# State scan of a decoder: elementwise products issued by VectorE instead of GpSimd, and input rows stored 65 words apart instead of 64

## The chip, the cores and the metric

The kernel runs on one core of one Trainium2 chip. The metric is the device time of one launch in microseconds (us). VectorE is called DVE in the profile, ScalarE ACT, GpSimd POOL, TensorE PE, and SyncE SP. The whole program is a decoder with twelve sublayers that follow one another; the change touches only one stage of the first sublayer, the state scan.

## The reference, cut to what matters

The first sublayer computes, for every batch and head, a 16 by 16 state that is carried over 1024 tokens. All tensors are float32.

```python
def step(wkv, x):
    d, a, knt, rk, vt, rt = x
    tmp = jnp.einsum('bhj,bhjk->bhk', a * knt, wkv)
    wkv = d[..., None] * wkv - knt[..., None] * tmp[:, :, None, :] + vt[..., None] * rk[:, :, None, :]
    return (wkv, jnp.einsum('bhij,bhj->bhi', wkv, rt))
wkv0 = jnp.zeros((B, H, N, N), queries.dtype)
_, out_t = jax.lax.scan(step, wkv0, xs)
```

With 2 batches, 16 heads and N = 16, there are 32 states of 16 by 16. The product `vt * rk` does not depend on the state, and the reading of the state with `rt` does not feed back into it; only the rest is sequential over tokens.

## The kernel before

The scan is the function `state_scan`. The 128 partitions hold 32 (batch, head) pairs times KG = 4 groups of the index k, so that one partition holds KD = 4 values of k times D = 16 values of j: 64 numbers of state. The 1024 tokens are cut into NSC = 16 chunks of SC = 64 tokens. Everything that belongs to a chunk has two buffers, `u` = 0 or 1.

The inputs of a chunk come by DMA from rows in DRAM, issued by SP (lines 3441 to 3444). `jin` holds decay, akn, kn and v, each as 16 rows (j) of 64 tokens; `kin` holds rk and r, each as 4 rows (k) of 64 tokens. One token of `jin` is therefore read as 16 words, each one row of 64 words (256 bytes) behind the one before.

For every chunk GpSimd makes two sets of products: `make_add` (line 3471) multiplies v by rk for all 64 tokens and writes `add`, four instructions of 128 x 1024 elements, one for each k; its first operand walks `jin` across the rows. `make_read` (line 3480) multiplies the states `hist` by r and writes `read`, again four instructions of 128 x 1024. In GpSimd's loop the products `add` of chunk n+1 stand ahead of the products `read` of chunk n, each behind its waits: `add` waits for the loads of its chunk and for chunk n-1's states to be finished, `read` for the states of its own chunk.

VectorE does the sequential part, 64 steps of six instructions per chunk, each on 128 x 64 elements: two products with the state (lines 3534 and 3535, both read `jin` across its rows), a sum over j (3537), the addition of `add` (3539), a product with kn (3541, reads `jin` across its rows), and the subtraction that writes the new state into `hist` (3543). The instructions of a step wait for each other through the semaphore `step`. VectorE's loop runs 8 times over two chunks.

TensorE sums `read` over partitions with a matrix of ones and zeros (line 3502), ScalarE copies the sums out of PSUM (line 3514), and SP stores them to DRAM. A load of chunk n+2 is issued by SP behind the store of chunk n. A `Signal` is a semaphore that starts with a credit, so that `wait(n)` with n at or below zero passes at once.

Of the kernel before, what the change touches and what calls it, by code (L numbers as in the profile page):

```python
# [11 lines left out]
ALU = mybir.AluOpType  # L12
# [3 lines left out]
P = 128  # L16
# [7 lines left out]
H, D = 16, 16  # L24
# [3 lines left out]
ds = bass.ds  # L28
# [3270 lines left out]
SC = 64  # L3299
NSC = T // SC  # L3300
KG = P // BH
KD = D // KG
# [90 lines left out]
def state_scan(k, rows, out_rows):  # L3393
# [9 lines left out]
    by_k = [rows[n].rearrange("(s k) t -> s k t", k=D) for n in ("rk", "r")]  # L3403
    outs = out_rows.rearrange("(s j) t -> s j t", j=D)
    with k.sublayer("L0s") as (sb, sem):
        jin = sb("jin", [P, 2, 4, D, SC])
        kin = sb("kin", [P, 2, 2, KD, SC])
        add = sb("add", [P, 2, SC, KD, D])
        hist = sb("hist", [P, 2, SC, KD, D])
        read = sb("read", [P, SC, KD, D])  # L3410
        t_a, t_b, t_c, t_d = (sb(f"t{n}", [P, KD, D]) for n in range(4))
        t_s = sb("ts", [P, KD])
        pick = sb("pick", [P, BH])
        out = sb("out", [BH, 2, D, SC])
        step = sem("step")
        landed = [Signal(sem(f"landed{u}")) for u in range(2)]
        pick_landed = sem("pick_landed")
        add_ready, hist_ready, read_ready, sum_ready, out_ready = (
            Signal(sem(n)) for n in ("add_ready", "hist_ready", "read_ready", "sum_ready", "out_ready"))
        stored = Signal(sem("stored"), credit=32)  # L3420
        LOADS = 6 * KG
        HALF = 512 // D
        NH = SC // HALF
        state0 = hist[:, 1, SC - 1]

        with nc.Block() as block:
            @block.sync
            def _(sp):
                sp.dma_start(pick[:], k.inp["c_bh"]).then_inc(pick_landed, 16)
                for s in (*landed, stored):  # L3430
                    s.start(sp)

                def load(i, u):

                    n = i * 2 + u
                    hist_ready.wait(sp, n - 1)
                    read_ready.wait(sp, n - 1)
                    add_ready.wait(sp, n - 1)
                    for g in range(KG):
                        p = slice(g * BH, (g + 1) * BH)  # L3440
                        for a, src in enumerate(by_j):
                            sp.dma_start(jin[p, u, a], src[:, :, ds(n * SC, SC)]).then_inc(landed[u].sem, 16)
                        for a, src in enumerate(by_k):
                            sp.dma_start(kin[p, u, a], src[:, g * KD:(g + 1) * KD, ds(n * SC, SC)]).then_inc(landed[u].sem, 16)

                def store(i, u):
                    n = i * 2 + u
                    out_ready.wait(sp, (n + 1) * NH)
                    sp.dma_start(outs[:, :, ds(n * SC, SC)], out[:, u]).then_inc(stored.sem, 16)

                load(0, 0)
                load(0, 1)
                with sp.Fori(0, NSC // 2 - 1) as i:
                    for u in range(2):
                        store(i, u)
                        load(i + 1, u)
                for u in range(2):
                    store(NSC // 2 - 1, u)
                stored.wait(sp, 16 * NSC)

            @block.gpsimd
            def _(pool):
                add_ready.start(pool)
                read_ready.start(pool)

                def make_add(i, u):
                    n = i * 2 + u
                    landed[u].wait(pool, (i + 1) * 16 * LOADS)
                    hist_ready.wait(pool, n - 1)
                    for c in range(KD):  # L3470
                        a = pool.tensor_tensor(add[:, u, :, c, :], jin[:, u, 3].rearrange("p j t -> p t j"),  # L3471
                                               kin[:, u, 0, c, :].unsqueeze(2).broadcast_to([P, SC, D]), ALU.mult)
                    a.then_inc(add_ready.sem, 1)

                def make_read(i, u):
                    n = i * 2 + u
                    hist_ready.wait(pool, n + 1)
                    sum_ready.wait(pool, n * NH)
                    for c in range(KD):
                        a = pool.tensor_tensor(read[:, :, c, :], hist[:, u, :, c, :], kin[:, u, 1, c, :].unsqueeze(2).broadcast_to([P, SC, D]), ALU.mult)  # L3480
                    a.then_inc(read_ready.sem, 1)

                make_add(0, 0)
                with pool.Fori(0, NSC // 2 - 1) as i:
                    make_add(i, 1)
                    make_read(i, 0)
                    make_add(i + 1, 0)
                    make_read(i, 1)
                make_add(NSC // 2 - 1, 1)
                make_read(NSC // 2 - 1, 0)  # L3490
                make_read(NSC // 2 - 1, 1)

            @block.tensor
            def _(pe):
                sum_ready.start(pe)
                pe.wait_ge(pick_landed, 16)
                with pe.Fori(0, NSC) as n:
                    read_ready.wait(pe, n + 1)
                    for half in range(NH):
                        out_ready.wait(pe, n * NH + half + 1 - NH)  # L3500
                        for c in range(KD):
                            mm = pe.matmul(k.ps[half][:BH, :], pick[:], read[:, ts(half, HALF), c, :], start=c == 0, stop=c == KD - 1)  # L3502
                        mm.then_inc(sum_ready.sem, 1)

            @block.scalar
            def _(act):
                out_ready.start(act)
                with act.Fori(0, NSC // 2) as i:
                    for u in range(2):
                        n = i * 2 + u  # L3510
                        stored.wait(act, (n - 1) * 16)
                        for half in range(NH):
                            sum_ready.wait(act, n * NH + half + 1)
                            act.activation(out[:, u, :, ts(half, HALF)], k.ps[half][:BH, :].rearrange("s (t j) -> s j t", j=D), ACT.Copy).then_inc(out_ready.sem, 1)  # L3514

            @block.vector
            def _(dve):
                hist_ready.start(dve)
                dve.memset(state0, 0.0).then_inc(step, 1)
                dve.wait_ge(step, 1)  # L3520
                with dve.Fori(0, NSC // 2) as i:
                    for u in range(2):
                        n = i * 2 + u
                        dve.sem_clear(step)
                        landed[u].wait(dve, (i + 1) * 16 * LOADS)
                        add_ready.wait(dve, n + 1)
                        read_ready.wait(dve, n - 1)
                        done = 0
                        for t in range(SC):
                            prev = hist[:, u, t - 1] if t else hist[:, 1 - u, SC - 1]  # L3530
                            row = lambda a: jin[:, u, a, :, t].unsqueeze(1).broadcast_to([P, KD, D])
                            if t:
                                dve.wait_ge(step, done)
                            dve.tensor_tensor(t_a[:], prev, row(1), ALU.mult).then_inc(step, 1)  # L3534
                            dve.tensor_tensor(t_b[:], prev, row(0), ALU.mult).then_inc(step, 1)  # L3535
                            dve.wait_ge(step, done + 1)
                            dve.tensor_reduce(t_s[:], t_a[:], AX.X, ALU.add).then_inc(step, 1)  # L3537
                            dve.wait_ge(step, done + 2)
                            dve.tensor_tensor(t_c[:], t_b[:], add[:, u, t], ALU.add).then_inc(step, 1)  # L3539
                            dve.wait_ge(step, done + 3)  # L3540
                            dve.tensor_tensor(t_d[:], row(2), t_s[:].unsqueeze(2).broadcast_to([P, KD, D]), ALU.mult).then_inc(step, 1)  # L3541
                            dve.wait_ge(step, done + 5)
                            last = dve.tensor_tensor(hist[:, u, t], t_c[:], t_d[:], ALU.subtract)  # L3543
                            last.then_inc(step, 1)
                            done += 6
                        dve.wait_ge(step, done)
                        dve.sem_inc(hist_ready.sem, 1)  # L3547


def rwkv(k):  # L3550
# [165 lines left out]
```

## Time and profile before

| | us |
|---|---|
| median of 3 runs | 5993.31 (5990.27 to 5995.56) |
| the profiled execution | 5992.27 |
| its span, first to last instruction | 5990.5 |
| busy: PE / DVE / ACT / POOL | 3481.3 / 3151.1 / 1158.0 / 595.6 |

The profile cuts the span into 40 slices of 150 us each and gives the busy share of each engine in tenths. The state scan lies in slices 4 to 13 (about 438 to 1891 us from the start): there DVE stands at 9 in nearly every slice and PE at 0 or 1. Of the chain of waits that ended last the page shows only the last few per cent of the span, all in the last sublayer, so it says nothing on the scan. The rows below are read from the timeline (instructions in order of time), from the groups of instructions by line (busy time, mean duration, idle time ahead of them and who ended it), and from the view of one line.

### The profile page before, as it was taken

Reading aid. Unit: us, or ns where it says so; the run is one execution under the profiler, and the core shown is the slowest. Engines: PE = TensorE matmul, PEld = TensorE weight load, DVE = VectorE, ACT = ScalarE, POOL = GpSimd, SP = SyncE. Lnnn points to the kernel's source line nnn. Section 1 sums busy time; section 2 is a strip of 40 time slices with the busy share of each in tenths; the row PEclk is TensorE's granted clock in tenths of the full one; section 3 lists DMA queues with packets and bytes.
Section 4 is the critical chain, followed back from the end, with each engine's and each line's share of the span. In section 5 each row is a group of like instructions: output and inputs, shape, how many; then the busy total and the mean of one; then the engine's idle time right before and its main releaser. Section 6 shows DMA issues by size and latency. Waiting matters only on the chain. (4 is left out here: it accounts for less than half of the span.)

```text
span 5990.5 us, 63850 instructions
## 1 busy us (share of the span) xinstructions
PE 3481.3 (58%) x20012; PEld 2249.4 (38%) x20012; DVE 3151.1 (53%) x10041; ACT 1158.0 (19%) x3167; POOL 595.6 (10%) x372
## 2 busy tenths in 40 slices
PE   3640101101102693998668878447789585677997
PEld 1220000000000362887268855225445363453555
DVE  1219999999996372112346557776210003664562
ACT  1100000000000270222210017442111011241551
POOL 0001122112111002001121400000000112000000
PEclk8875555555556796999766668759689797788999
DMA  1020101111110002443000000000000132000000
GB/s 60 32 75 20 34 17 34 30 21 34 25 25 16 15 2 114 175 175 144 23 8 0 7 10 4 19 0 8 6 36 0 44 130 63 1 13 2 1 1 30
DMA packets 233710, 217.79 MB, mean 36 GB/s; under 512 B 179144, under 2 KB 213529, under 8 KB 228954
## 3 DMA queue, kind: packets, MB, share of 16 engines
q1 hardware_dynamic: 219226, 114.86, 7.0%
q0 software_dynamic: 14208, 99.63, 4.7%
q8 instruction: 126, 2.06, 0.1%
q14 instruction: 150, 1.23, 0.1%
HBM read 171.45 MB, written 42.99 MB: 36 GB/s over the span
## 5 line engine op out<-in xcount | busy, mean ns | idle before, releaser
L3502 PE MATMUL psum<-L0s_read,L0s_pick 128*32 128x512 f32 x256 | 149.5, 751 | 1335.8 <-POOL L0s_read L3480 1335.8
L3502 PEld LDWEIGHTS psum<-L0s_read,L0s_pick 128*32 128x32 f32 x256 | 32.8, 134 | 1452.4 <-issue 1452.4
L3534 DVE TENSOR_TENSOR L0s_t<-L0s_hist,L0s_jin 128x64 f32<-128x64 f32 x1024 | 314.1, 307 | 91.1 <-POOL L0s_add L3471 28.0
L3535 DVE TENSOR_TENSOR L0s_t<-L0s_hist,L0s_jin 128x64 f32<-128x64 f32 x1024 | 318.2, 311 | 0.0
L3514 ACT ACTIVATE L0s_out<-psum 32x512 f32<-32x512 f32 x32 | 18.8, 587 | 1508.0 <-PE psum L3502 1508.0
L2612 PE MATMUL psum<-L0f_xc,L0f_w 128*128 128x256 f32 x1344 | 299.3, 381 | 7.8 <-DMA L0f_w<-in_L_ffn_experts,L0f_experts 7.8
L3541 DVE TENSOR_TENSOR L0s_t<-L0s_jin,L0s_ts 128x64 f32<-128x64 f32 x1024 | 298.4, 291 | 0.0
L3543 DVE TENSOR_TENSOR L0s_hist<-L0s_t 128x64 f32<-128x64 f32 x1024 | 254.2, 248 | 35.2
L3539 DVE TENSOR_TENSOR L0s_t<-L0s_t,L0s_add 128x64 f32<-128x64 f32 x1024 | 271.8, 265 | 0.0
L2612 PEld LDWEIGHTS psum<-L0f_xc,L0f_w 128*128 128x128 f32 x1344 | 254.7, 191 | 41.9 <-issue 8.2
L2654 DVE TENSOR_TENSOR L0f_inner_h<-psum,L0f_gated 128x256 f32<-128x256 f32 x168 | 71.3, 424 | 363.8 <-ACT L0f_gated L2632 363.7
L3471 POOL TENSOR_TENSOR L0s_add<-L0s_jin,L0s_kin 128x1024 f32<-128x1024 f32 x64 | 158.1, 2499 | 848.5 <-DMA L0s_kin<-L0a_rows_r 848.5
L3191 PE MATMUL psum<-L1a_pick,L1a_qk 128*128 128x8 f32 x1088 | 208.5, 337 | 47.9 <-POOL L1a_qk L3170 47.9
L3191 PEld LDWEIGHTS psum<-L1a_pick,L1a_qk 128*128 128x128 f32 x1088 | 207.2, 300 | 49.6 <-DMA L1a_spread<-in_c_spread 48.2
L2793 PE MATMUL psum<-L2r_h,L2r_w 128*128 128x512 f32 x512 | 220.8, 593 | 3.1 <-ACT L2r_h L2814 3.1
L3537 DVE TENSOR_REDUCE L0s_ts<-L0s_t 128x4 f32<-128x64 f32 x1024 | 216.7, 212 | 0.0
L3210 PE MATMUL psum<-L1a_attnT,L1a_spread 128*128 128x128 f32 (+1 forms) x1088 | 172.1, 328 | 45.1 <-DVE L1a_pv L3283 23.5
L3480 POOL TENSOR_TENSOR L0s_read<-L0s_hist,L0s_kin 128x1024 f32<-128x1024 f32 x64 | 121.9, 1934 | 761.6 <-DVEq L3547 761.6
L2821 DVE COPY L2f_logits<-psum 128x32 f32 x4 | 0.8, 192 | 354.0 <-PE psum L2801 354.0
L3170 POOL TENSOR_TENSOR L1a_qk<-L1a_qs,L1a_ks 128x2176 f32<-128x2176 f32 x32 | 143.5, 4506 | 435.4 <-SPq L3160 277.3
L3210 PEld LDWEIGHTS psum<-L1a_attnT,L1a_spread 128*128 128x128 f32 (+1 forms) x1088 | 162.2, 237 | 59.4 <-DVE L1a_pv L3283 26.6
L274 PE MATMUL psum<-ident,xr 128*128 128x128 f32 x352 | 90.9, 352 | 154.8 <-DVE xr L239 99.1
(813 smaller groups left out, 7528.8 us busy)
## 6 DMA issues: line engine op xcount, KB each, us to landing
L2f_w<-in_L_ffn_eW POOLq DMA_DIRECT2D x16, 1024.0 KB, 8.5
L0s_jin<-L0a_rows_decay SPq DMA_DIRECT2D x64, 128.0 KB, 3.0
L0s_jin<-L0a_rows_akn SPq DMA_DIRECT2D x64, 128.0 KB, 3.2
L0s_jin<-L0a_rows_kn SPq DMA_DIRECT2D x64, 128.0 KB, 3.4
L0s_jin<-L0a_rows_v SPq DMA_DIRECT2D x64, 128.0 KB, 3.3
L0f_slot_rows<-L0f_slots_zero SPq DMA_DIRECT2D x6, 1024.0 KB, 8.7
L0f_x<-L0f_slot_rows SPq DMA_DIRECT2D x24, 256.0 KB, 9.4
L0f_out_rows<-L0f_y SPq DMA_DIRECT2D x24, 256.0 KB, 9.5
```

Of the source, the lines that this page charges most:

```text
L2612: mm = pe.matmul(k.ps[m % 4][:, ts(half, ST)], v[:, u, c, ts(m, P)], xc[:, u, c, :], start=c == 0, stop=c == CH - 1)
L2793: mm = pe.matmul(k.ps[m % 4], w2[:, c, ts(m, P)], h1[:, c, :], start=c == 0, stop=c == MH8 - 1)
L3191: mm = pe.matmul(s_banks[u][:, t, ts(c, HC)], qk[:, u, c, t, :], pick[:], start=True, stop=True)
L3210: mm = pe.matmul(k.ps[1 + n % 4][:, ts(t % 4, P)], spread[:rows, c, t % 8, :], attnT[:rows, t // 8, :], start=True, stop=True)
L3471: a = pool.tensor_tensor(add[:, u, :, c, :], jin[:, u, 3].rearrange("p j t -> p t j"), kin[:, u, 0, c, :].unsqueeze(2).broadcast_to([P, SC ...
L3502: mm = pe.matmul(k.ps[half][:BH, :], pick[:], read[:, ts(half, HALF), c, :], start=c == 0, stop=c == KD - 1)
L3534: dve.tensor_tensor(t_a[:], prev, row(1), ALU.mult).then_inc(step, 1)
L3535: dve.tensor_tensor(t_b[:], prev, row(0), ALU.mult).then_inc(step, 1)
L3537: dve.tensor_reduce(t_s[:], t_a[:], AX.X, ALU.add).then_inc(step, 1)
L3539: dve.tensor_tensor(t_c[:], t_b[:], add[:, u, t], ALU.add).then_inc(step, 1)
L3541: dve.tensor_tensor(t_d[:], row(2), t_s[:].unsqueeze(2).broadcast_to([P, KD, D]), ALU.mult).then_inc(step, 1)
L3543: last = dve.tensor_tensor(hist[:, u, t], t_c[:], t_d[:], ALU.subtract)
```

## The change

GpSimd's block is removed. VectorE's block gets the two functions: `make_add` is called at the head of each chunk, right ahead of its 64 steps, and `make_read` right behind them. The rows of `jin` are 65 words apart in memory, of which 64 are loaded and used. ScalarE's wait for a stored output buffer asks for one more store than before.

```diff
-        jin = sb("jin", [P, 2, 4, D, SC])
+        jin = sb("jin", [P, 2, 4, D, SC + 1])
...
-                            sp.dma_start(jin[p, u, a], src[:, :, ds(n * SC, SC)]).then_inc(landed[u].sem, 16)
+                            sp.dma_start(jin[p, u, a, :, 0:SC], src[:, :, ds(n * SC, SC)]).then_inc(landed[u].sem, 16)
...
-            @block.gpsimd
-            def _(pool):
...
-                make_add(0, 0)
-                with pool.Fori(0, NSC // 2 - 1) as i:
-                    make_add(i, 1)
-                    make_read(i, 0)
-                    make_add(i + 1, 0)
-                    make_read(i, 1)
...
-                        stored.wait(act, (n - 1) * 16)
+                        stored.wait(act, n * 16)
...
             def _(dve):
-                hist_ready.start(dve)
+                for x in (hist_ready, add_ready, read_ready):
+                    x.start(dve)
+
+                def make_add(u):
+                    for c in range(KD):
+                        a = dve.tensor_tensor(add[:, u, :, c, :], jin[:, u, 3, :, 0:SC].rearrange("p j t -> p t j"),
+                                              kin[:, u, 0, c, :].unsqueeze(2).broadcast_to([P, SC, D]), ALU.mult)
+                    a.then_inc(add_ready.sem, 1)
+
+                def make_read(n, u):
+                    hist_ready.wait(dve, n + 1)
+                    sum_ready.wait(dve, n * NH)
+                    for c in range(KD):
+                        a = dve.tensor_tensor(read[:, :, c, :], hist[:, u, :, c, :], kin[:, u, 1, c, :].unsqueeze(2).broadcast_to([P, SC, D]), ALU.mult)
+                    a.then_inc(read_ready.sem, 1)
...
                         landed[u].wait(dve, (i + 1) * 16 * LOADS)
+                        make_add(u)
                         add_ready.wait(dve, n + 1)
-                        read_ready.wait(dve, n - 1)
...
                         dve.sem_inc(hist_ready.sem, 1)
+                        make_read(n, u)
```

The order in which the instructions stand on VectorE, between the first and the second chunk of its loop body, before (L3543 is the last subtraction of a chunk, L3534 the first product of the next, ISA and REGISTER_ALU are semaphore and register instructions):

```order
567 L3541 TENSOR_TENSOR L0s_t<-L0s_jin,L0s_ts 128x64
568 L3543 TENSOR_TENSOR L0s_hist<-L0s_t 128x64
569 L3524 ISA
570 L87 REGISTER_ALU x2
571 L3534 TENSOR_TENSOR L0s_t<-L0s_hist,L0s_jin 128x64
572 L3535 TENSOR_TENSOR L0s_t<-L0s_hist,L0s_jin 128x64
```

The same place of VectorE after the change (L3525 is the last subtraction of a chunk, L3499 is `make_read`, L3491 `make_add`, L3516 the first product of the next chunk):

```order
568 L3523 TENSOR_TENSOR L0s_t<-L0s_jin,L0s_ts 128x64
569 L3525 TENSOR_TENSOR L0s_hist<-L0s_t 128x64
570 L87 ISA
571 L3499 TENSOR_TENSOR L0s_read<-L0s_hist,L0s_kin 128x64x16 x4
572 L3506 ISA
573 L3491 TENSOR_TENSOR L0s_add<-L0s_jin,L0s_kin 128x64x16 x4
574 L87 REGISTER_ALU
575 L3516 TENSOR_TENSOR L0s_t<-L0s_hist,L0s_jin 128x64
```

Eight products of 128 x 1024 now stand between the last instruction of one chunk and the first of the next. At the end of VectorE's loop body, where the branch back to its head stands (COMPARE_AND_BRANCH), the order is now:

```order
960 L3499 TENSOR_TENSOR L0s_read<-L0s_hist,L0s_kin 128x64x16 x4
961 L3503 REGISTER_ALU
962 L3503 COMPARE_AND_BRANCH
963 L3426 UNCONDITIONAL_BRANCH
964 L3065 UNCONDITIONAL_BRANCH
```

The four `read` products stand ahead of the branch; the `add` products of the next chunk stand behind it, at the head of the loop. On GpSimd, before, the loop of products stood like this:

```order
12 L3471 TENSOR_TENSOR L0s_add<-L0s_jin,L0s_kin 128x64x16 x4
13 L87 REGISTER_ALU
14 L87 ISA
15 L3480 TENSOR_TENSOR L0s_read<-L0s_hist,L0s_kin 128x64x16 x4
16 L87 ISA x2
17 L3471 TENSOR_TENSOR L0s_add<-L0s_jin,L0s_kin 128x64x16 x4
18 L87 REGISTER_ALU
19 L87 ISA
20 L3480 TENSOR_TENSOR L0s_read<-L0s_hist,L0s_kin 128x64x16 x4
21 L3484 REGISTER_ALU
22 L3484 COMPARE_AND_BRANCH
```

None of these is left on GpSimd. What SP issues is the same, in the same order.

## Rows read from the trace of the kernel before

**Rows 1.** The page's slices: busy tenths of DVE and POOL in 40 slices
```profile
DVE  1219999999996372112346557776210003664562
POOL 0001122112111002001121400000000112000000
```

**Rows 2.** Groups by line: count, busy us, mean ns, idle us before and its releaser
```profile
L3535 DVE TENSOR_TENSOR L0s_t<-L0s_hist,L0s_jin 128x64 f32<-128x64 f32 x1024 | 318.2, 311 | 0.0
...
L3502 PE MATMUL psum<-L0s_read,L0s_pick 128*32 128x512 f32 x256 | 149.5, 751 | 1335.8 <-POOL L0s_read L3480 1335.8
...
L3471 POOL TENSOR_TENSOR L0s_add<-L0s_jin,L0s_kin 128x1024 f32<-128x1024 f32 x64 | 158.1, 2499 | 848.5 <-DMA L0s_kin<-L0a_rows_r 848.5
...
L3480 POOL TENSOR_TENSOR L0s_read<-L0s_hist,L0s_kin 128x1024 f32<-128x1024 f32 x64 | 121.9, 1934 | 761.6 <-DVEq L3547 761.6
```

**Rows 3.** Timeline, GpSimd alone: start us, length us, merged bursts of four products
```profile
438.29 9.80 POOL L3471 TENSOR_TENSOR L0s_add<-L0s_jin,L0s_kin 128x1024 f32<-128x1024 f32 x4 [437.82 <-DMA L0s_kin<-L0a_rows_r]
...
531.94 7.62 POOL L3480 TENSOR_TENSOR L0s_read<-L0s_hist,L0s_kin 128x1024 f32<-128x1024 f32 x4 [68.67 <-DVEq L3547]
568.63 9.92 POOL L3471 TENSOR_TENSOR L0s_add<-L0s_jin,L0s_kin 128x1024 f32<-128x1024 f32 x4 [29.07 <-DMA L0s_kin<-L0a_rows_r]
...
1801.39 7.62 POOL L3480 TENSOR_TENSOR L0s_read<-L0s_hist,L0s_kin 128x1024 f32<-128x1024 f32 x4 [44.54 <-DVEq L3547]
1882.99 7.56 POOL L3480 TENSOR_TENSOR L0s_read<-L0s_hist,L0s_kin 128x1024 f32<-128x1024 f32 x4 [73.97 <-DVEq L3547]
```

**Rows 4.** Timeline of VectorE: one undisturbed step, and the eighteenth behind it
```profile
1000.38 0.27 DVE L3534 TENSOR_TENSOR L0s_t<-L0s_hist,L0s_jin 128x64 f32<-128x64 f32 x1
...
1000.57 0.26 DVE L3535 TENSOR_TENSOR L0s_t<-L0s_hist,L0s_jin 128x64 f32<-128x64 f32 x1
1000.74 0.21 DVE L3537 TENSOR_REDUCE L0s_ts<-L0s_t 128x4 f32<-128x64 f32 x1
...
1000.87 0.21 DVE L3539 TENSOR_TENSOR L0s_t<-L0s_t,L0s_add 128x64 f32<-128x64 f32 x1
1001.00 0.25 DVE L3541 TENSOR_TENSOR L0s_t<-L0s_jin,L0s_ts 128x64 f32<-128x64 f32 x1
...
1001.29 0.23 DVE L3543 TENSOR_TENSOR L0s_hist<-L0s_t 128x64 f32<-128x64 f32 x1
...
1021.36 0.27 DVE L3534 TENSOR_TENSOR L0s_t<-L0s_hist,L0s_jin 128x64 f32<-128x64 f32 x1
```

**Rows 5.** Timeline of VectorE at a chunk's start, and around a burst of `add`
```profile
532.13 1.86 DVE L3534 TENSOR_TENSOR L0s_t<-L0s_hist,L0s_jin 128x64 f32<-128x64 f32 x1 [0.41 <-DVE L0s_hist L3543]
...
539.94 0.27 DVE L3534 TENSOR_TENSOR L0s_t<-L0s_hist,L0s_jin 128x64 f32<-128x64 f32 x1
...
567.99 0.27 DVE L3534 TENSOR_TENSOR L0s_t<-L0s_hist,L0s_jin 128x64 f32<-128x64 f32 x1
...
579.10 0.27 DVE L3534 TENSOR_TENSOR L0s_t<-L0s_hist,L0s_jin 128x64 f32<-128x64 f32 x1
```

**Rows 6.** Timeline of VectorE: first instruction behind its loop's branch back
```profile
625.76 0.61 DVE L3534 TENSOR_TENSOR L0s_t<-L0s_hist,L0s_jin 128x64 f32<-128x64 f32 x1 [3.55 <-DMA L0a_rows_v<-L0a_v]
```

**Rows 7.** View of one line: duration ns min/median/max of lines 3539 and 3541
```profile
L3539 DVE TENSOR_TENSOR L0s_t<-L0s_t,L0s_add x1024: 206/214/2387, 448.7 to 1882.2; 128x64 f32<-128x64 f32 x171
L3541 DVE TENSOR_TENSOR L0s_t<-L0s_jin,L0s_ts x1024: 244/251/2518, 448.8 to 1882.3; 128x64 f32<-128x64 f32 x171
```

**Rows 8.** Groups by line and shape, VectorE, other sublayers: busy us, mean ns
```profile
L3287 DVE TENSOR_REDUCE L1a_qT<-L1a_pv 128x2176 f32 x24 | 93.6, 3901 | 3.7 <-DVE L1a_pv L3283 1.9
...
L1571 DVE TENSOR_TENSOR L3a_a_prob<-L3a_a_prob,L3a_band 128x1024 f32<-128x1024 f32 x56 | 65.4, 1208 | 17.7 <-ACT L3a_a_prob L1551 17.7
...
L3265 DVE TENSOR_REDUCE L1a_top<-L1a_s 128x16 f32<-128x272 f32 x16 | 9.7, 609 | 0.5
...
L1749 DVE TENSOR_REDUCE L1f_mean_part<-L1f_w 128x1 f32<-128x2048 f32 x2 | 4.5, 2282 | 12.8 <-PEq L70 12.8
...
L3604 DVE TENSOR_TENSOR L0a_r<-L0a_r,L0a_z 128x4096 f32<-128x4096 f32 x1 | 4.4, 4426 | 18.5 <-PEq L70 18.5
```

In rows 8, line 3287 sums 17 numbers that lie 128 words apart, 128 times over; line 3265 takes the largest of 17 numbers that lie 16 words apart, 16 times over. The other three read their operands word after word.

More of the change, by code:

```diff
@@ L3459, in _ @@
                 stored.wait(sp, 16 * NSC)
-            @block.gpsimd
-            def _(pool):
[L3463 to L3481, printed above, removed]
-                make_add(0, 0)
-                with pool.Fori(0, NSC // 2 - 1) as i:
-                    make_add(i, 1)
-                    make_read(i, 0)
-                    make_add(i + 1, 0)
-                    make_read(i, 1)
-                make_add(NSC // 2 - 1, 1)
-                make_read(NSC // 2 - 1, 0)
-                make_read(NSC // 2 - 1, 1)
             @block.tensor
```

## The prediction

> **What bounds the kernel now.** I read the slices first: in the stretch of the scan, slices 4 to 13, VectorE stands at 9 in nearly every slice [rows 1]. The groups by line say why the others wait: TensorE's matmuls of the scan are busy for 149.5 us and idle for 1335.8 us, waiting for `read` [rows 2], and GpSimd waits for loads or for VectorE's finished chunk. So the scan is VectorE's chain of 1024 steps, and its length is what counts. It runs from 438.29, where GpSimd starts the first `add`, to 1882.99 + 7.56 = 1890.55, where the last `read` ends [rows 3]: 1452.3 us of the 5990.5 us span. All else in the program stays as it is, so only this stretch is recalculated. The profiled execution took 5992.27 us, 1.8 us more than its span, and the median of the runs is 5993.31, 0.02% away; I take them as the same.
>
> The next view is VectorE's timeline. An undisturbed step: eighteen of them lie between 1000.38 and 1021.36 [rows 4], so one is 20.98 / 18 = 1.1656 us and 64 of them are 74.6 us. The chunks in the middle are longer than that: fourteen lie between the `read` bursts at 531.94 and at 1801.39 [rows 3], which gives 1269.45 / 14 = 90.7 us each. So 16.1 us of each chunk are not steps. The timeline shows where they go. At 532.13 GpSimd's four `read` products have just begun, and line 3534, otherwise 0.27 us long, takes 1.86 us; the next step begins only at 539.94 [rows 4, 5]. This is 7.8 us in place of 1.17, so the `read` burst costs 6.6 us, beside a gap of 0.41 us at the chunk's boundary. From 567.99 to 579.10 two steps take 11.11 us in place of 2.33, and GpSimd's `add` burst lies exactly there, 568.63 to 578.55 [rows 3, 5]: it costs 8.8 us. 6.6 + 8.8 + 0.4 is 15.8 of the 16.1. Each GpSimd product stops one VectorE instruction with two operands in SBUF for about its own length. What looks like parallel work costs VectorE 15.4 us for 17.5 us of GpSimd's. The trade is therefore not "free work moved onto the critical engine": its price today is almost its full length.
>
> **The change part by part.**
>
> *Products gone from GpSimd.* The 15.4 us per chunk of stopped VectorE instructions go. The steps go back to 74.6 us a chunk.
>
> *`read` products on VectorE.* Four of 1024 elements per chunk. Both tensors are read in runs of 16 consecutive words; the factor r is one word repeated 16 times. The nearest row is line 1571, a product of the same size read word after word: 1208 ns [rows 8]. Back to back, VectorE's instructions overlap a little: line 3535 starts 0.19 us after line 3534, which lasts 0.27 [rows 4], so 0.08 us less per instruction. I take 1.13 us each, 4.5 us per chunk. Bounds: 1.13 below, and above the price of operands read across rows (next item, 1.83).
>
> *`add` products on VectorE.* Four of 1024 elements, but v is read across the rows of `jin`, a new place every word. What that costs is seen in line 3287, whose 2176 words lie 128 words apart: 3901 ns; and in line 3265, 272 words that lie 16 apart: 609 ns [rows 8]. Words in sequence cost (4426 - 1208) / (4096 - 1024) = 1.05 ns each and a fixed 135 ns; the reduction of line 1749 fits this too, 135 + 2048 x 1.05 = 2280 against 2282 [rows 8]. With the same fixed part, line 3287 pays (3901 - 135) / 2176 = 1.73 ns a word and line 3265 pays (609 - 135) / 272 = 1.74. In the scan itself line 3541, which reads `jin` across the rows, has a median of 251 ns and line 3539, which does not, 214 [rows 7]: 37 ns more for 64 words, 0.6 ns a word. So 135 + 1024 x 1.73 = 1.91 us, less the overlap 1.83 us; by line 3541 it would be 1.72. I take 1.83, as two lines with a size near this one agree; 7.3 us per chunk. Bounds: 1.13 if the new spacing removes the penalty, 2.45 if VectorE takes as long as GpSimd does (9.80 / 4, rows 3).
>
> *Handing over.* The boundary gap of 0.41 us [rows 5] stays. VectorE now waits for its own `add` before the first step (about 0.1 us, the overlap that is lost) and for its own count of finished chunks before `read` (GpSimd began 0.2 us behind it). Together 0.6 us per chunk.
>
> *The branch back.* Behind the loop's branch VectorE starts 3.55 us late, against 0.41 at the other boundary [rows 5, 6]; there are 7 such branches. Before, GpSimd's `read` burst ran in that gap (the step that follows is stopped for less), so it was covered. Now the four `read` products stand ahead of the branch and can cover it only if VectorE's sequencer runs ahead of them. No row shows how far it does. Price: 0 if all is covered, 7 x 3.14 = 22 us if none is. I take 5 us, since 4.5 us of products stand there and the stall is 3.1.
> The Trainium skill, "Runtime: NRT & Kernel Launch", section "Instruction fetch mechanics", says that a taken branch to code outside the window forces a fetch before execution can go on; read strictly this puts the stall behind whatever is queued. The trace agrees that a stall is there (3.55 us), and no run here shows yet how much of it is hidden. By that rule without any run-ahead the sum below would be 5954.
>
> *Rows 65 words apart.* Lines 3534, 3535 and 3541 read `jin` across its rows, and so does `add`. The change of spacing helps only if the penalty comes from the particular distance of 64. The rows speak against it: at 16 words and at 128 words the price per word is the same, 1.73 [rows 8], and line 3541 at 64 words pays 0.6 ns more than in sequence, near the 0.7 that 1.73 - 1.05 makes. All three distances are multiples of 16, though, so an odd one is not excluded. I take nothing. If the penalty vanished altogether: the starts of 3535 and 3537 would come at 0.13 spacing, as between 3537, 3539 and 3541, in place of 0.19 and 0.17, which is 0.10 us, and 3541 would be 0.04 us shorter [rows 4, 7]: 0.14 x 1024 = 143 us, and 64 `add` products x 0.70 = 45 us, 188 us in all.
> The Trainium skill, "SBUF — State Buffer", section "Door 1: The DMA port swizzle (why `[64,N]` ≈ `[32,N]`)", says that consecutive accesses stay at full rate within a 16-byte line and that each access crossing to a new line pays. By it 65 words pay as 64 do, the penalty stays, and the sum is 5937; by the idea that only the distance of 64 is bad the sum is 5749. The trace so far agrees with the rule, in that 16, 64 and 128 words all pay.
>
> *Loads, stores, ScalarE.* The loads are issued as before, behind the store of a chunk. GpSimd could start `add` at 568.63, 37 us into a chunk of 90 us, because its data had landed [rows 3]; VectorE needs the same data only at the chunk's end, so some 50 us of steps cover them. ScalarE's stricter wait asks for the store of the chunk before, which ended most of a chunk ago. Both cost nothing; the first load, exposed today, stays exposed.
>
> **The sum.** A chunk: 74.6 + 7.3 + 4.5 + 0.6 = 87.0 us. Sixteen, with the first `add` and the last `read` counted in, are 1392, and with 5 us for the branches 1397 us, against 1452.3. The gain is 55 us: 5992.3 - 55 = 5937 us. From the small unknowns alone (`add` at 1.72: -7; branches 0 or 22: -5, +17) it lies between 5920 and 5960.
>
> **The rivals.**
>
> *The spacing matters.* Full removal of the penalty gives 5937 - 188 = 5749, half of it about 5843. For it: every distance that the trace shows is a multiple of 16 words. Against: the price is the same at three such distances, and small shifts of 4 bytes leave each word in another place of memory than the last all the same.
>
> *VectorE takes GpSimd's time for the products (slower).* Place: the eight products of each chunk, now wholly on the path. If they cost there what they cost on GpSimd, 9.8 and 7.6 us, a chunk is 74.6 + 17.4 + 0.6 = 92.6, sixteen and the branches 1487, and the kernel takes 6027. It decides from where the eight products exceed (1452.3 - 5) / 16 - 75.2 = 15.3 us per chunk, 1.9 us each; I have 11.8 together. Against it: GpSimd takes 1.9 to 2.5 us for 1024 elements, where VectorE takes 1.2 in sequence [rows 2, 8].
>
> *The gain is eaten.* `read` costs the price of crossing too (+0.70 x 64 = 45 us), since its runs are only 16 words long and 64 words apart, and the branches' 3.1 us are all exposed (+17): 5999. For it: no product with such runs is in rows; against it: GpSimd does `read` 0.57 us faster than `add` [rows 2], so the runs are cheap for it.
>
> **How the numbers follow.** Forecast 0.70; the spacing matters 0.16, half of that in full and half in part; the gain is eaten 0.08; VectorE as slow as GpSimd 0.06. The range from 5800 to 5975 leaves out the full removal (0.08), the slow case (0.06) and most of the third (0.04). A change below 0.2%, 12 us, can hardly be told from none. Faster by more: 0.70 + 0.16 = 0.86. Within: 0.06, slower 0.08, from the last two.
>
> **What would show it.** GpSimd has no row in the scan. Lines 3534 to 3543 lose their long maxima (2.4 us) and their means fall to the medians (3539 to 214, 3541 to 251). `add` on VectorE has a mean near 1.9 us and `read` near 1.2, 64 each. Chunks are 87 us apart. The clean step is still 1.17 us; 1.03 would mean that the spacing acts. Idle time at the branch back: near 0 if it is covered. The prediction is wrong if `read` is above 1.5 us, if the step moves, or if the first instructions of a chunk wait for loads.

## The result, and the profile after

The changed kernel takes 5960.66 us (median of 4 runs, 5951.93 to 5965.28) against 5992.93 us before (4 runs, 5990.27 to 5995.56): a ratio of 0.9944, with a 95% interval from 0.9927 to 0.9962. It is faster, by 32 us; the forecast was 55. The profiled execution took 5965.28 us, its span 5963.4.

First the groups of instructions of the changed kernel, by line and shape (count, busy us, mean ns, idle us before and who ended it). Lines 3516 and 3517 are the two products with the state, 3521 the addition of `add`, 3523 the product with kn, 3491 and 3499 the products `add` and `read`:

```profile
L3516 DVE TENSOR_TENSOR L0s_t<-L0s_hist,L0s_jin 128x64 f32<-128x64 f32 x1024 | 278.9, 272 | 35.2
L3517 DVE TENSOR_TENSOR L0s_t<-L0s_hist,L0s_jin 128x64 f32<-128x64 f32 x1024 | 271.8, 265 | 0.0
L3523 DVE TENSOR_TENSOR L0s_t<-L0s_jin,L0s_ts 128x64 f32<-128x64 f32 x1024 | 264.4, 258 | 0.0
...
L3521 DVE TENSOR_TENSOR L0s_t<-L0s_t,L0s_add 128x64 f32<-128x64 f32 x1024 | 220.8, 216 | 0.0
...
L3470 PE MATMUL psum<-L0s_read,L0s_pick 128*32 128x512 f32 x256 | 148.2, 745 | 1296.6 <-DVE L0s_read L3499 1296.6
L3491 DVE TENSOR_TENSOR L0s_add<-L0s_jin,L0s_kin 128x1024 f32<-128x1024 f32 x64 | 122.5, 1976 | 17.8 <-DMA L0s_kin<-L0a_rows_r 17.8
L3499 DVE TENSOR_TENSOR L0s_read<-L0s_hist,L0s_kin 128x1024 f32<-128x1024 f32 x64 | 74.1, 1220 | 4.1 <-DVEq L3529 4.1
```

The view of one line gives the shortest, median and longest duration (ns) and the first and last start (us), to be set beside [rows 7]:

```profile
L3521 DVE TENSOR_TENSOR L0s_t<-L0s_t,L0s_add x1024: 207/216/222, 450.5 to 1849.2; 128x64 f32<-128x64 f32 x171
L3523 DVE TENSOR_TENSOR L0s_t<-L0s_jin,L0s_ts x1024: 253/258/268, 450.6 to 1849.4; 128x64 f32<-128x64 f32 x171
L3499 DVE TENSOR_TENSOR L0s_read<-L0s_hist,L0s_kin x64: 1218/1219/1225, 526.0 to 1853.5; 128x1024 f32<-128x1024 f32 x64
```

The addition of `add` took up to 2387 ns before [rows 7] and now never more than 222, and line 3517 has a mean of 265 ns where it was 311 [rows 2]: the stopped instructions are gone. But line 3523, which reads the inputs across their rows, has a median of 258 where it was 251; the line that does not read them, 3521, stands at 216 against 214. `read` costs 1.22 us each, `add` 1.98.

Then the timeline of VectorE around the branch back of its loop, on the changed kernel (start us, length us):

```profile
613.78 0.22 DVE L3525 TENSOR_TENSOR L0s_hist<-L0s_t 128x64 f32<-128x64 f32 x1
614.27 4.63 DVE L3499 TENSOR_TENSOR L0s_read<-L0s_hist,L0s_kin 128x1024 f32<-128x1024 f32 x4 [0.27 <-DVEq L3529]
618.82 7.67 DVE L3491 TENSOR_TENSOR L0s_add<-L0s_jin,L0s_kin 128x1024 f32<-128x1024 f32 x4
626.52 0.27 DVE L3516 TENSOR_TENSOR L0s_t<-L0s_hist,L0s_jin 128x64 f32<-128x64 f32 x1
```

The branch stands between the `read` burst and the `add` burst, and there is no idle time ahead of `add`: the 3.55 us of [rows 6] are covered in full. The eight products fill the boundary from 614.27 to 626.52, 12.2 us.

The starts of the first and the last `read` product give the length of a chunk: 525.99 and 1853.5, less three spacings of 1.14 inside the last burst, divided by 15, is 88.3 us. An undisturbed step is (525.51 - 514.86) / 9 = 1.183 us, where it was 1.166 [rows 4]:

```profile
514.86 0.23 DVE L3525 TENSOR_TENSOR L0s_hist<-L0s_t 128x64 f32<-128x64 f32 x1
...
525.51 0.22 DVE L3525 TENSOR_TENSOR L0s_hist<-L0s_t 128x64 f32<-128x64 f32 x1
```

So 88.3 is 64 x 1.183 = 75.7, plus 4.6 for `read`, 7.7 for `add`, and 0.3 for handing over.

From the first product at 442.29 to the end of the last `read` at 1853.5 + 1.2 the scan takes 1412.4 us, 39.9 less than the 1452.3 of before. The whole span gains only 27.1. The first product starts 4.0 us later than before (438.29 in [rows 3]), and from the scan's last store to the end of the span the changed kernel takes 4098.6 us against 4089.4 before, although that code is the same. In the profiles of all twelve kernels this last stretch lies between 4079 and 4099 us, in no order that the edits explain. So some 20 us of the total are not set by the scan at all, and in what follows the length of a chunk says more than a few us of total time.

### The profile page after: what moved, and what is told of

Same layout as the page of the kernel before. It is cut to its first block and busy times, and to the rows that moved or that the text cites. A ratio compares the mean times of both kernels' runs of the same rounds, so it can differ in the third digit from the quotient of the medians.

```text
span 5963.4 us, 63781 instructions
## 1 busy us (share of the span) xinstructions
PE 3492.2 (59%) x20012; PEld 2253.1 (38%) x20012; DVE 3153.3 (53%) x10169; ACT 1158.0 (19%) x3167; POOL 315.4 (5%) x244
## 5 line engine op out<-in xcount | busy, mean ns | idle before, releaser
L3516 DVE TENSOR_TENSOR L0s_t<-L0s_hist,L0s_jin 128x64 f32<-128x64 f32 x1024 | 278.9, 272 | 35.2
L3517 DVE TENSOR_TENSOR L0s_t<-L0s_hist,L0s_jin 128x64 f32<-128x64 f32 x1024 | 271.8, 265 | 0.0
L3523 DVE TENSOR_TENSOR L0s_t<-L0s_jin,L0s_ts 128x64 f32<-128x64 f32 x1024 | 264.4, 258 | 0.0
L3525 DVE TENSOR_TENSOR L0s_hist<-L0s_t 128x64 f32<-128x64 f32 x1024 | 230.3, 225 | 35.5
L3521 DVE TENSOR_TENSOR L0s_t<-L0s_t,L0s_add 128x64 f32<-128x64 f32 x1024 | 220.8, 216 | 0.0
L2513 POOL DMA_INDIRECT L0f_slot_rows<-L0f_send_rows,L0f_slots x32 | 31.2, 974 | 2296.6 <-DVE L0f_send_rows L2506 2287.7
L2619 PE MATMUL psum<-L0f_w,L0f_inner_h 128*128 128x256 f32 x672 | 149.0, 379 | 0.0
```

Source lines behind the costliest of these rows:

```text
L2619: mm = pe.matmul(out_bank[u][:, ts(a, C)], inner_h[:, u, m, ts(a, P)], w2[:, u, m, :], start=m == 0, stop=m == MI - 1)
```

## The experiments

Ten kernels were run. The ratio is always to the kernel before, timed on the same chip.

### Rows 64 words apart again

```diff
-        jin = sb("jin", [P, 2, 4, D, SC + 1])
+        jin = sb("jin", [P, 2, 4, D, SC])
```

> The changed kernel with rows of the inputs 64 words apart again, nothing else. Theory A (the odd spacing itself costs: in the changed kernel an undisturbed step is 1.183 us against 1.166 before, and an add product 1.98 us against the 1.91 worked out): the step returns to 1.166 us, the medians of the three lines that read the inputs across their rows return from 272, 266 and 258 ns to 266, 258 and 251, an add product takes 1.91 us, a chunk is 88.3 - 64 x 0.0177 - 4 x 0.07 = 86.9 us, and the kernel gains 22 us on the changed one, about 5939 us, ratio 0.991. Theory B (the step is slower for another cause, such as where the tiles or the code lie, or GpSimd being silent): the step stays at 1.18 us and the time at 5961, ratio 0.9944.

Measured: 5935.3 us, ratio 0.9899 [0.9884, 0.9914]. By the view of one line (duration ns min/median/max, first and last start):

```profile
L3516 DVE TENSOR_TENSOR L0s_t<-L0s_hist,L0s_jin x1024: 264/266/279, 448.1 to 1823.3; 128x64 f32<-128x64 f32 x171
L3523 DVE TENSOR_TENSOR L0s_t<-L0s_jin,L0s_ts x1024: 247/252/256, 448.7 to 1824.0; 128x64 f32<-128x64 f32 x171
L3491 DVE TENSOR_TENSOR L0s_add<-L0s_jin,L0s_kin x64: 1867/1885/1971, 440.8 to 1747.8; 128x1024 f32<-128x1024 f32 x64
```

The step is back at its old durations and `add` at 1.885 us. Theory A holds: the padding to 65 words costs 5960.7 - 5935.3 = 25 us, of which the scan itself shows 1.5 us in each of 16 chunks, 24 us, and the move of the products alone gains 58.

### The padding alone, in the kernel before

```diff
-        jin = sb("jin", [P, 2, 4, D, SC])
+        jin = sb("jin", [P, 2, 4, D, SC + 1])
...
-                            sp.dma_start(jin[p, u, a], src[:, :, ds(n * SC, SC)]).then_inc(landed[u].sem, 16)
+                            sp.dma_start(jin[p, u, a, :, 0:SC], src[:, :, ds(n * SC, SC)]).then_inc(landed[u].sem, 16)
...
-                        a = pool.tensor_tensor(add[:, u, :, c, :], jin[:, u, 3].rearrange("p j t -> p t j"),
+                        a = pool.tensor_tensor(add[:, u, :, c, :], jin[:, u, 3, :, 0:SC].rearrange("p j t -> p t j"),
```

> The kernel before (products on GpSimd) with rows of the inputs 65 words apart, nothing else. Theory A: undisturbed steps are 1.183 us, 1024 x 0.0177 = 18 us slower than before, about 6011 us, ratio 1.003; GpSimd's add products may be some hundredths longer too. Theory B: step 1.166 us and 5993 us, ratio 1.000. A spacing that helps, as the change may suppose, would show a step below 1.166 us.

Measured: 6004.74 us, ratio 1.0022 [1.0012, 1.0031], 12 us slower. From the same view of this kernel:

```profile
L3534 DVE TENSOR_TENSOR L0s_t<-L0s_hist,L0s_jin x1024: 270/272/2394, 451.9 to 1899.2; 128x64 f32<-128x64 f32 x171
L3541 DVE TENSOR_TENSOR L0s_t<-L0s_jin,L0s_ts x1024: 250/257/2466, 452.5 to 1899.8; 128x64 f32<-128x64 f32 x171
```

The medians moved as in the changed kernel (257 against 251 in [rows 7]), so this cost on the steps has nothing to do with who makes the products. The 18 us expected were too many. GpSimd's `add` products got shorter, a mean of 2437 ns against 2499 [rows 2]; if they stop VectorE for that much less, 64 x 0.062 = 4 us, 14 of the 18 are left, against 12 measured. No run tests this part alone. That VectorE pays for the odd distance and GpSimd does not, I had not expected.

### The same distance, but every other tile moved

```diff
-        jin = sb("jin", [P, 2, 4, D, SC + 1])
+        jin = sb("jin", [P, 2, 4, D, SC])
+        sb("shift", [P, 128])
```

> The control for the spacing: rows 64 words apart, and an unused tile of 128 words behind the input tile, so that every tile behind it lies 512 bytes further on, where the padding to 65 words had put it. If the spacing itself costs (theory A), the time is that of 64 words, first product of a step 266 ns, add product 1.89 us, a chunk 86.8 us, about 5935 us, ratio 0.990. If the place of the other tiles costs (rival), it is that of 65 words: 272 ns, 1.98 us, 88.3 us, about 5960, ratio 0.994.

Measured: 5930.21 us, ratio 0.9900 [0.9883, 0.9916]; line 3492, `add` here, has a median of 1891 ns. The rival falls, as the time and the durations are those of 64 words with nothing moved: it is the distance between the rows, not the place of the tiles behind them.

### Other distances: 66, 68 and 72 words

The edit is `SC + 2`, `SC + 4` or `SC + 8` in the same line.

> The changed kernel with rows 68 words apart (16 bytes more than 64 words, where 65 words are 4 bytes more). Theory C (65 costs because the 16 words of a token no longer lie at one offset within 16 bytes): 68 behaves as 64, undisturbed step 1.166 us, first product 266 ns, about 5935 us, ratio 0.990. Theory D (any distance that isn't a multiple of 64 words costs): 68 behaves as 65, step 1.183 us, 5961 us, ratio 0.994. Theory E (spreading helps once it goes by whole 16 bytes): step below 1.166 us and add products below 1.88 us, ratio under 0.988.

> The changed kernel with rows 66 words apart. Theory C: two different offsets within 16 bytes instead of four, the cost lies between those of 64 and 65, or at that of 65: 5935 to 5961 us. Theory D: as 65, 5961 us. If 66 costs nothing over 64 the odd distance alone is the cause (offset within 8 bytes).

> Rows 72 words apart. So far an add product takes 1.89 us at 64 words, 1.98 at 65, 2.03 at 66, 1.97 at 68. Theory D (a distance that isn't a multiple of 64 words costs, however little or much it is off): 1.97 to 2.03 us, 5955 to 5970 us, ratio 0.994 to 0.997. Rival (the cost falls off as the distance goes by more, and vanishes at a multiple of 32 bytes): 1.89 us, 5935 us, ratio 0.990.

| words between rows | `add` product, median ns | first product of a step, median ns | chunk, us | time, us | ratio |
|---|---|---|---|---|---|
| 64 | 1885 | 266 | 86.8 | 5935.30 | 0.9899 [0.9884, 0.9914] |
| 65 | 1976 | 272 | 88.3 | 5960.66 | 0.9944 [0.9927, 0.9962] |
| 66 | 2031 | 276 | 89.3 | 5970.86 | 0.9966 [0.9954, 0.9979] |
| 68 | 1970 | 271 | 88.0 | 5953.82 | 0.9941 [0.9925, 0.9958] |
| 72 | 1989 | 273 | 88.4 | 5957.55 | 0.9939 [0.9922, 0.9956] |

The chunk is worked out as above, from the first and the last `read`. Theory C falls: at 68 words the 16 words of a token lie at one offset within 16 bytes again, and yet it costs as at 65. Theory E falls too, as nothing got faster. Theory D fits in that each distance that isn't 64 costs, but not in that all cost the same, since 66 is the dearest. Between 65, 68 and 72 there is little to choose: their `add` medians lie within 19 ns, and 64 words alone gave 1885 and 1891 ns in its two kernels. Which property of the distance sets the price stays open; the runs show only that 64 is the cheapest of the five and that none of the others comes near the price of reading in sequence (below).

### Where the branch's stall went

One wait is added at the end of VectorE's loop body in the changed kernel:

```diff
                         make_read(n, u)
+                        if u == 1:
+                            read_ready.wait(dve, n + 1)
```

> The changed kernel with one more wait of VectorE, at the end of its loop body only: it waits for its own last read product before the branch back. Theory A (the stall of the branch back, 3.1 us, runs beside the four read products, which the sequencer has handed on before it branches): the stall comes out into the open, VectorE idles 3 to 3.5 us ahead of the add products behind each of the 7 branches, and the kernel is 7 x 3.2 = 22 us slower than the changed one, about 5983 us, ratio 0.998. Theory B (the stall has gone for another cause, such as the loop's code lying elsewhere): the wait costs only its own hand-over, 0.1 to 0.2 us at each of 8 places, about 1 us: 5962, ratio 0.995.

Measured: 5978.68 us, ratio 0.9975 [0.9966, 0.9985], 18 us slower than the changed kernel. The view of `add`'s line shows VectorE's idle time ahead of it (us, times), and the timeline one case:

```profile
L3491 DVE TENSOR_TENSOR L0s_add<-L0s_jin,L0s_kin x64: 1954/1977/1996, 442.3 to 1794.6; 128x1024 f32<-128x1024 f32 x64
its engine sat idle before it (us, times) until:
  issue: 22.9, 7
...
614.19 4.63 DVE L3499 TENSOR_TENSOR L0s_read<-L0s_hist,L0s_kin 128x1024 f32<-128x1024 f32 x4 [0.27 <-DVEq L3529]
622.06 7.67 DVE L3491 TENSOR_TENSOR L0s_add<-L0s_jin,L0s_kin 128x1024 f32<-128x1024 f32 x4 [3.24 <-issue]
```

Seven stalls of 3.3 us are in the open, 22.9 us, and the last `read` starts 22.5 us later than in the changed kernel (1876.0 against 1853.5). Theory A holds: without the wait the sequencer hands on the four `read` products and branches while they run, and the stall is over before they end.
The Trainium skill, "Runtime: NRT & Kernel Launch", section "Instruction fetch mechanics", says that a taken branch to code outside the window stalls until it is fetched. The trace agrees in that a stall follows each taken branch, 3.24 us in the case shown; it does not show the fetch itself. The two runs add that this stall runs beside what the engine already has in hand.

### What GpSimd's work cost VectorE

In the kernel before, GpSimd fills the two tiles with zeros in place of the products; one product of 16 elements stays ahead of each burst and carries its waits. So this kernel leaves out both sets of products, and its output is not that of the reference. The edit for `read`; `add` is changed in the same way:

```diff
+                    pool.tensor_tensor(read[:, 0, 0, :], hist[:, u, 0, 0, :], kin[:, u, 1, 0, 0:D], ALU.mult)
                     for c in range(KD):
-                        a = pool.tensor_tensor(read[:, :, c, :], hist[:, u, :, c, :], kin[:, u, 1, c, :].unsqueeze(2).broadcast_to([P, SC, D]), ALU.mult)
+                        a = pool.memset(read[:, (1 if c == 0 else 0):, c, :], 0.0)
```

> The kernel before, but GpSimd doesn't compute the products: it fills the same two tiles with zeros, in as many instructions of the same size plus one product of 16 elements that carries the wait. The sums are left out of the computation. Theory A (a GpSimd instruction that reads SBUF stops a VectorE instruction with two SBUF operands, and that alone was the 15.4 us per chunk): VectorE's lines lose their maxima above 1 us except for the tiny products, a chunk takes 74.6 us of steps and a gap of 0.4 us, at the 7 branches back 3.5 us are open, and the scan shortens by 16 x 15.4 - 7 x 3.1 = 225 us, about 5770 us, ratio 0.963. Theory B (any GpSimd work stops VectorE, writes as well): the steps beside the bursts are still stopped for as long as the fills run, and the gain is only what the fills are shorter than the products.

Measured: 5775.33 us, ratio 0.9638 [0.9623, 0.9652]. The timeline of this kernel, first GpSimd's burst of fills, which runs from 519.07 to 522.68, and then VectorE inside and behind it:

```profile
519.07 3.61 POOL L3481 MEMSET L0s_read<- 128x1008 f32 x4
519.09 0.28 DVE L3535 TENSOR_TENSOR L0s_t<-L0s_hist,L0s_jin 128x64 f32<-128x64 f32 x1 [0.41 <-DVE L0s_hist L3544]
...
521.96 0.21 DVE L3540 TENSOR_TENSOR L0s_t<-L0s_t,L0s_add 128x64 f32<-128x64 f32 x1
522.09 0.25 DVE L3542 TENSOR_TENSOR L0s_t<-L0s_jin,L0s_ts 128x64 f32<-128x64 f32 x1
522.37 0.23 DVE L3544 TENSOR_TENSOR L0s_hist<-L0s_t 128x64 f32<-128x64 f32 x1
...
523.12 0.22 DVE L3540 TENSOR_TENSOR L0s_t<-L0s_t,L0s_add 128x64 f32<-128x64 f32 x1
523.26 0.26 DVE L3542 TENSOR_TENSOR L0s_t<-L0s_jin,L0s_ts 128x64 f32<-128x64 f32 x1
523.54 0.22 DVE L3544 TENSOR_TENSOR L0s_hist<-L0s_t 128x64 f32<-128x64 f32 x1
```

Beside a fill VectorE's instructions last 0.21 to 0.28 us, at most 0.02 us more than alone; the first product of a chunk lasts 0.28 us here, where it lasted 1.86 beside a product of GpSimd [rows 5]. The longest first product of a step is 307 ns in the whole run. By the starts of the first and the last burst of `read`'s fills (519.1 and 1670.0, less three spacings of 0.95) a chunk is 76.5 us where it was 90.7: 74.6 of steps, the gap of 0.4, and half of the 3.1 us of a branch back. The expectation of 225 us was nearly met (218), the branch's stall included, which is in the open here (24.8 us in 7 idle times).
The Trainium skill, "SBUF — State Buffer", section "Who interferes with whom", says that a VectorE instruction with two SBUF inputs contends with a GpSimd instruction that reads SBUF and not with one that only writes it. Both halves agree with the traces: 1.86 us beside a product, 0.28 us beside a fill.

### The inputs reordered by ScalarE

ScalarE copies v of every chunk into a tile `vt` where the 16 words of a token lie side by side, one chunk ahead; rows 64 words apart, the products on VectorE.

```diff
+        vt = sb("vt", [P, SC, D])
...
+                def stage(i, u):
+                    landed[u].wait(act, (i + 1) * 16 * LOADS)
+                    add_ready.wait(act, i * 2 + u)
+                    act.activation(vt[:], jin[:, u, 3].rearrange("p j t -> p t j"), ACT.Copy).then_inc(staged.sem, 1)
...
-                        a = dve.tensor_tensor(add[:, u, :, c, :], jin[:, u, 3, :, 0:SC].rearrange("p j t -> p t j"),
+                        a = dve.tensor_tensor(add[:, u, :, c, :], vt[:],
```

> Rows 64 words apart, products on VectorE; ScalarE, idle in the scan, copies v of each chunk ahead of time into a tile where the 16 words of a token lie side by side, and the add products read that tile. Theory A (the price of the add products over the read products is the reading across rows): an add product falls from 1.885 us to that of a read product, 1.22 us, 4 x 0.66 = 2.7 us a chunk, 42 us in all less some 2 us for the first copy, ahead of the first product: about 5895 us, ratio 0.984. Rival (the add product is slow by its size, its output or its repeated operand): it stays near 1.9 us and the time at 5937.

Measured: 5889.48 us, ratio 0.9834 [0.9818, 0.9851]. The groups by line: `add`, and ScalarE's copies.

```profile
L3508 DVE TENSOR_TENSOR L0s_add<-L0s_vt,L0s_kin 128x1024 f32<-128x1024 f32 x64 | 74.0, 1217 | 19.5 <-ACT L0s_vt L3483 19.5
...
L3483 ACT ACTIVATE L0s_vt<-L0s_jin 128x1024 f32<-128x1024 f32 x16 | 31.4, 1962 | 341.1 <-DMA L0s_kin<-L0a_rows_r 341.1
```

`add` costs the same as `read` once it reads in sequence, 1217 ns. So the whole excess of 1.89 us over 1.22 was the order of reading.

The last kernel does this for all four inputs. `jin` and `add` have one buffer instead of two, to make room for the new tile, so a chunk's load now waits for ScalarE's copies of the chunk before.

```diff
-        jin = sb("jin", [P, 2, 4, D, SC + 1])
+        jin = sb("jin", [P, 4, D, SC])
+        jt = sb("jt", [P, 2, 4, SC, D])
...
-                            row = lambda a: jin[:, u, a, :, t].unsqueeze(1).broadcast_to([P, KD, D])
+                            row = lambda a: jt[:, u, a, t, :].unsqueeze(1).broadcast_to([P, KD, D])
```

> As the last, but ScalarE reorders all four inputs (decay, akn, kn, v), so that no instruction of VectorE reads across rows; the inputs and add have one buffer instead of two to make room. Theory A (the three lines of a step pay 40 to 50 ns each for reading across rows, and all of it is on the chain): the medians of the three fall to 215 to 225 ns, a step from 1.166 to about 1.03 us, 1024 x 0.14 = 143 us, with the 42 us of the add products less 5 us for the first four copies: 5937 - 180 = 5757 us, ratio 0.961. Rival (the start of an instruction waits for the end of the one before it and the hand-over of its semaphore, so only the 35 ns of line 3541 count): step 1.13 us, about 5860 us, ratio 0.978.

Measured: 5773.15 us, ratio 0.9640 [0.9624, 0.9656], with the full computation. Groups by line, then the timeline of one step:

```profile
L3536 DVE TENSOR_TENSOR L0s_t<-L0s_hist,L0s_jt 128x64 f32<-128x64 f32 x1024 | 230.1, 225 | 35.2
...
L3537 DVE TENSOR_TENSOR L0s_t<-L0s_hist,L0s_jt 128x64 f32<-128x64 f32 x1024 | 222.5, 217 | 0.0
L3543 DVE TENSOR_TENSOR L0s_t<-L0s_jt,L0s_ts 128x64 f32<-128x64 f32 x1024 | 221.9, 217 | 0.0
...
L3484 ACT ACTIVATE L0s_jt<-L0s_jin 128x1024 f32<-128x1024 f32 x64 | 119.6, 1943 | 345.3 <-DMA L0s_kin<-L0a_rows_r 345.3
...
604.76 0.23 DVE L3536 TENSOR_TENSOR L0s_t<-L0s_hist,L0s_jt 128x64 f32<-128x64 f32 x1
604.90 0.22 DVE L3537 TENSOR_TENSOR L0s_t<-L0s_hist,L0s_jt 128x64 f32<-128x64 f32 x1
605.04 0.21 DVE L3539 TENSOR_REDUCE L0s_ts<-L0s_t 128x4 f32<-128x64 f32 x1
...
611.05 0.23 DVE L3536 TENSOR_TENSOR L0s_t<-L0s_hist,L0s_jt 128x64 f32<-128x64 f32 x1
```

Six steps lie between 604.76 and 611.05, 1.048 us each, where 1.03 was expected: the second product starts 0.14 us behind the first and the sum 0.14 us behind the second, where 0.13 was taken for both. So the steps gave 120 us and not 143; with 43 us of `add` and 6 us lost ahead of the first product (446.95 against 440.8) that makes 157, against 5935.3 - 5773.2 = 162 measured. The rival, 5860, falls. ScalarE's 64 copies take 1.94 us each and VectorE waited for them once, at the start. This version beats the kernel before by 3.6% and the changed one by 188 us.

## Why the prediction was right or wrong

**What bounds the scan** was right: it is VectorE's chain. The version with all inputs reordered took 162 us off the kernel against rows of 64 words, and the terms of VectorE's chain make 157 of them. The fills in place of products confirm the price of GpSimd's work: 218 us measured, with the branch's stall in the open.

**All else stays as it is** held only within some us. Where 55 us were forecast, the scan gave 39.9 in the profiled executions, and the medians of whole runs show 32. The 8 us between these two went outside the scan, where the same code varies by 20 us from kernel to kernel.

**`read` on VectorE** was right: 1.13 us spacing and 4.5 us per chunk were forecast, 4.63 us from start to end of four were measured.

**`add` on VectorE** was right for rows 64 words apart: 1.91 us forecast from two reductions in another sublayer, 1.885 measured. In the changed kernel it is 1.976, which belongs to the next step.

**Rows 65 words apart** is the step that failed. I took nothing for it and bounded it only by a gain of 188 us, although an unseen effect needs bounds on both sides. In truth it costs: 17 ns on a step, 1.1 us a chunk, and 0.09 us on an `add` product (1976 against 1885 ns), 0.4 us a chunk. That makes 88.3 - 86.8 = 1.5 us a chunk, 24 us in all, and 25 us in the times with and without it. By the prediction's own sign, "if the step moves", this step was wrong: 1.183 us against 1.166. The forecast of 5937 was within 2 us of the kernel with rows of 64 words (5935.3) and 24 us from the one that was asked for. That nearness is partly luck. The profiled scan with 64 words takes 1388.6 us (440.8 to 1828.2 + 1.2), 8 less than the 1397 of the sum, and the difference was lost outside the scan. The rival "the spacing matters" had the right place and the wrong sign.

**The rule on 16-byte lines.** In the changed kernel, as at 64 words, every word read across rows pays: 1.976 us for `add` against 1.220 for `read`. The Trainium skill, "SBUF — State Buffer", section "Door 1: The DMA port swizzle (why `[64,N]` ≈ `[32,N]`)", has each access that crosses to a new line pay. The trace agrees (1217 ns once v lies in sequence). I took from it that 64 and 65 words cost the same, since each word crosses in both. The measurement differs, 1885 against 1976 ns, and the measurement decides; it is the difference that my sum left out.

**The branch back** was mis-sized by 5 us: 0 where I took 5. The cover is complete: ahead of `add` nothing idles in the changed kernel, and 22.9 us do in the run with the added wait.

**Handing over** was taken at 0.6 us a chunk, though the prediction's own parts (0.41, 0.1 and 0.2) add to 0.7, and it is 0.3. This and the branch together are 10 us too many, and they hid part of the 24 us of the padding.

**Loads, stores, ScalarE** cost nothing, as forecast: the only wait for a load ahead of `add` is the first one, 17.8 us, which was there before.

The slow rival fell because VectorE's products cost 1.22 and 1.98 us, 12.3 together per chunk, under the deciding 15.3. Of "the gain is eaten" neither half came: `read` pays next to nothing for its short runs (1220 ns against 1208 for the product in sequence [rows 8]), and the stall is hidden.

## What to carry to other kernels

Here products on GpSimd, which read SBUF, were not parallel work beside VectorE's instructions with two operands in SBUF. Look in the timeline for VectorE instructions that last as long as GpSimd's, and compare their total with what the work would cost on VectorE itself. An operand whose consecutive words lay 64 words apart cost VectorE 0.67 us more on a product of 1024 elements, and 35 to 42 ns more on one of 64; where ScalarE is idle, one copy into reading order pays that once, off the chain. Padding rows against such a price was no help here at any of four distances; change it alone and look at the medians before it goes in with something else.

## What the runs showed of the hardware that I had not expected

- The distance between the 16 words of a token changes what VectorE takes for the same product: 1.885 us at 64 words, 1.97 to 1.99 at 65, 68 and 72, 2.031 at 66. The cause is open.
- GpSimd is not slowed by 65 words: its `add` product has a mean of 2437 ns there and 2499 at 64.
- A stall of 3.24 us behind a loop's branch vanished wholly beside 4.6 us of products that stand ahead of the branch, if no wait for them stands between.
- ScalarE's copy of 1024 words across rows takes 1.94 us, about what VectorE's product of that order takes.
